# Order of a chunk's edge groups in two spline convolutions: from tile outermost to strip outermost

## The edit

The place of a group in the 128 innermost words of `outer` was tile, strip, side (`j r s`, over all 16 tiles); it becomes strip, round, tile of the round, side (`r n (j s)`). One copy of a bank used to write, for each tile, side and feature, single words 128 words apart, and to read the bank in its own order. It now goes through the features outermost: for each feature it writes 8 words side by side, and reads them from the bank at a step of 64 words (conv 2) or of 32 and 96 words in turn (conv 3). The copy from `py` to `turned` puts the groups back in the old order, by reading `py` at a step, two words at a time. The matmuls, the waits and the number of instructions stay as they are.

```diff
 # second_conv
-    by_round = outer[:, :, :, :].rearrange("p h f (j r s) -> p h r j s f", r=4, s=2)
+    by_round = outer[:, :, :, :].rearrange("p h f (r n e) -> p h r n f e", r=4, n=ROUNDS)
+    group_order = turned[:, :].rearrange("p (a r s) -> p a r s", r=4, s=2)
+    strip_order = py[:, 0:P].rearrange("p (r a s) -> p a r s", r=4, s=2)
 ...
                 for r in range(4):
-                    last = act.activation(by_round[:, half, r, rnd * TR:(rnd + 1) * TR],
-                                          pa[0:K3, r, 0:TR * P].rearrange("p (j s f) -> p j s f", s=2, f=width),
+                    last = act.activation(by_round[:, half, r, rnd].rearrange("p f (j s) -> p f j s", s=2),
+                                          pa[0:K3, r, 0:TR * P].rearrange("p (j s f) -> p f j s", s=2, f=width),
                                           ACT.Copy)
 ...
-                act.activation(turned[:, :], py[:, 0:P], ACT.Copy).then_inc(s_turned, 1)
+                act.activation(group_order, strip_order, ACT.Copy).then_inc(s_turned, 1)
 # third_conv: by_round, group_order, strip_order and the copy to turned as above, and
-                    last = act.activation(by_round[:, half, r, rnd * TR:(rnd + 1) * TR],
-                                          pa[0:K3, r, 0:TR * P].rearrange("p (j e s f) -> p e j s f", e=REP, s=2, f=F)[:, 0],
+                    last = act.activation(by_round[:, half, r, rnd].rearrange("p f (j s) -> p f j s", s=2),
+                                          pa[0:K3, r, 0:TR * P].rearrange("p (j e s f) -> p e f j s", e=REP, s=2, f=F)[:, 0],
                                           ACT.Copy)
```

## What the kernel has to compute

```python
def spline_conv(x, row, col, basis, idx, W, b):     # W: [K, Fin, Fout], K = 125
    z = jnp.einsum('ni,kio->nko', x, W).reshape(N * K, Fout)
    gathered = z[col[:, None] * K + idx]
    msg = jnp.einsum('es,eso->eo', basis, gathered)  # 8 of the 125 basis values are not zero
    out = jax.ops.segment_sum(msg, row, num_segments=N)
    deg = jax.ops.segment_sum(jnp.ones_like(msg[:, 0]), row, num_segments=N)
    return out / jnp.maximum(deg, 1.0)[:, None] + b
...
h = jax.nn.elu(spline_conv(h, row, col, basis, idx, stn2_w, stn2_b))       # conv 2, 64 features
...
new_pseudo = jnp.clip(pseudo + t[col] - t[row], 0.0, 1.0)
basis2, idx2 = spline_basis(new_pseudo)
return spline_conv(x, row, col, basis2, idx2, conv_w, conv_b)              # conv 3, 32 features
```

## Baseline

| | us |
|---|---|
| median of 3 executions | 12097.25 |
| lowest, highest | 12094.28, 12111.25 |
| profiled execution, its own time | 12105.2 |
| span of its profile | 12103.4 |
| conv 2 copies (L1577), first to last | 3880.3 to 7316.5 |
| conv 3 copies (L2060), first to last | 7515.6 to 9503.4 |

### Profiler output for the unedited kernel

How to read it: one execution, slowest core, us unless ns; L and a number is a source line. 1 busy time by engine, 2 the same in 40 slices (tenths; PEclk the granted TensorE clock), 3 DMA queues, 4 the chain that set the end, 5 groups by cost and what they waited for, 6 DMA issues and landing times. The chain is left out here.

```text
span 12103.4 us, 398706 instructions
## 1 busy us (share of the span) xinstructions
PE 8598.6 (71%) x143295; PEld 7655.5 (63%) x143296; DVE 8423.1 (70%) x18167; ACT 5748.5 (47%) x11114; POOL 7069.6 (58%) x6843
## 2 busy tenths in 40 slices
PE   7666666664663666666667775888888688888888
PEld 7566556563442555555556664777777578787876
DVE  5577777775883555555556663888888588888887
ACT  0000000001442666666667773677777466666665
POOL 0377777775336777777765511777777344444343
PEclk6555555555555888888889996999999777887787
DMA  1133333322002333333321111222222244444433
GB/s 37 25 73 67 67 67 68 68 68 36 6 6 57 110 105 105 105 105 110 107 85 57 50 49 27 62 62 60 61 60 61 61 127 129 127 129 127 128 128 97
DMA packets 825217, 932.41 MB, mean 77 GB/s; under 512 B 336761, under 2 KB 581965, under 8 KB 824631
## 3 DMA queue, kind: packets, MB, share of 16 engines
q1 hardware_dynamic: 641300, 726.75, 21.4%
q0 software_dynamic: 183840, 204.63, 6.4%
HBM read 610.58 MB, written 134.61 MB: 62 GB/s over the span
## 5 line engine op out<-in xcount | busy, mean ns | idle before, releaser
L1577 ACT ACTIVATE c_products<-c_pa 125x512 f32<-125x512 f32 x2368 | 2219.0, 1094 | 1323.6 <-PE c_pa L1621 1318.7
L765 POOL DMA_INDIRECT edges_by_rank<-rank_stage,rank_idx x1568 | 1815.7, 1158 | 504.9 <-issue 477.3
L1452 POOL DMA_INDIRECT c_near_ranked<-h_rows,c_idx x1568 | 1780.2, 1135 | 477.7 <-issue 477.7
L1621 PE MATMUL c_pa<-c_near_apart,c_basis 32*125 32x128 f32 x18944 | 756.9, 300 | 1307.5 <-ACT c_products L1577 755.9
L1901 POOL DMA_INDIRECT edges_b<-c_send_rows,c_send_idx x1184 | 1321.6, 1116 | 450.9 <-issue 347.8
L1621 PEld LDWEIGHTS c_pa<-c_near_apart,c_basis 32*125 32x125 f32 x18944 | 650.9, 200 | 1441.7 <-issue 1441.7
L2548 PE MATMUL acc_mi_mo<-msg,hot_e 128*128 128x32 bf16 x11328 | 1380.0, 190 | 128.4 <-DVE hot_e L2427 120.4
L2060 ACT ACTIVATE c_products<-c_pa 125x256 f32<-125x256 f32 x2368 | 1171.5, 651 | 608.9 <-PE c_pa L2143 607.6
L289 PE MATMUL acc_s<-hot_col,hot_row 128*123 128x78 f16 x3136 | 757.2, 410 | 949.2 <-ACT start_table L721 834.2
L1631 PE MATMUL c_py<-c_products,c_weights 125*64 125x128 f32 x18944 | 1391.0, 309 | 0.0
L2548 PE MATMUL acc_mi_mo<-msg_rest,hot_e 128*128 128x32 bf16 x11328 | 1357.1, 181 | 0.0
(11 more groups left out here) (406 smaller groups left out, 22286.2 us busy)
## 6 DMA issues: line engine op xcount, KB each, us to landing
own_d<-hparts SPq DMA_DIRECT2D x1888, 96.0 KB
rows<-local_rows SPq DMA_DIRECT2D x472, 256.0 KB, 3.9
hi_rows_in<-hi_rows SPq DMA_DIRECT2D x392, 256.0 KB
c_dst_rows_in<-dst_rows SPq DMA_DIRECT2D x148, 512.0 KB
near_by_rank<-c_near_ranked SPq DMA_DIRECT2D x98, 768.0 KB
rows_both<-hi_rows SPq DMA_DIRECT2D x196, 196.0 KB
near_h<-c_near_h SPq DMA_DIRECT2D x74, 512.0 KB
c_near<-near_h SPq DMA_DIRECT2D x148, 256.0 KB
```

What stands on the lines that cost most here:

```text
L765: pool.indirect_dma_start(g.ranked, bass.IndirectOffsetOnAxis(idx[:, r, q:q + 1], 0), stage[:, r, q, :], None, bounds_check=last_rank, oob ...
L1452: pool.indirect_dma_start(near[:, b, q, :], None, g.h1_rows, bass.IndirectOffsetOnAxis(idx[:, b, q:q + 1], 0), bounds_check=last_node, oob ...
L1577: last = act.activation(by_round[:, half, r, rnd * TR:(rnd + 1) * TR], pa[0:K3, r, 0:TR * P].rearrange("p (j s f) -> p j s f", s=2, f=widt ...
L1621: last = pe.matmul(pa[0:K3, r, j * P:(j + 1) * P], basis[at, q // HALF, q % HALF, :], apart[at, q // HALF, q % HALF, :, :], start=True, st ...
```

## Measured

Faster: a run takes 3.2% less time than it did.

The changed kernel takes 11716.32 us (median of 8 executions, 11698.9 to 11721.24) against 12100.89 us for the kernel before (8 executions, 12094.28 to 12118.64, taken beside it): ratio 0.9678, 95% interval 0.9667 to 0.9688. It is 385 us faster.

A forecast was written before the change was run, and what follows sets the result against it. Late conv 2 was taken as bound by ACT and PE's loop over four banks, early conv 2 and conv 3 by POOL. 12097 - 250 - 20, some lost to waits, gave about 11850 us, between 11785 and 12030.

The forecast's parts named there:

- The price of the walk: ACT's copies of 512 words: 1098 ns writing 128 words apart, 590 writing in a row; reading at a step looks cheap.
- The rival: ACT's stepped reads cost more than single-word writes, 1250 ns a copy, adding about 120 us, 12220; slower by over 0.2%: 0.09.
- No gain while POOL fetches: Early conv 2: gives nothing, as POOL's fetches and other DMAs fill most of the time and do not depend on ACT.
- the term for late conv 2: Conv 2 behind the fetches: 20.5 us a chunk falls to about 15, saving 5 us on each of 50 chunks, 250 us.
- Which engine ends the round: Late conv 2: copies fall to about 8 us a chunk, then PE ends the round at 14 us, about 15 with handovers.
- The allowance for waits: Whole kernel: some of the 250 and 20 us saved is lost to waits on DVE and POOL, giving about 11850 us.
- Conv 3: POOL's sends nearly without a gap; only 49.9 us in 1600 waiting for indices, and little else, recoverable: 20 us.

## Review

### Why the prediction was right in its direction and wrong in its size

**The main cause.** ACT copies each bank of outer products from PSUM into a layout where consecutive words lie 128 words apart. The kernel before wrote them one word at a time, at 1098 ns for 512 words; the change writes 8 in a row and takes 603 ns. That pays where ACT's copies and PE's matmuls took turns over the same four banks, in conv 2 after its last neighbour fetch: 54 chunks at 20.5 us became 54 at 14.5, 326 of the 385 us; from there DVE sets the pace of the loop. With the layout changed but single words written, the copy took 1090 ns and the kernel 12114.74 us beside 12113.25: the layout alone does nothing. With conv 2 alone changed the kernel took 11778.38 us, so 335 us are conv 2's.

**The price of the walk: right.** The prediction took the copy down to the 590 ns of a plain one, from a copy that wrote in a row and from a DVE instruction that read its bank at a step without a visible cost. It measured 603 ns. A plain copy of a bank on 126 partitions took 597 ns, so the stepped read costs at most about 6 ns. The rival, a stepped read dearer than the single-word writes (1250 ns), did not come.

**Why writes in a row are cheap: two words are enough.** With two words side by side, in the old layout and with the plain copy to `turned`, the copy took 627 ns and the kernel 11740.1 us, 373 us less than the kernel before. So it is not a price for each jump. The Trainium skill, "SBUF — State Buffer", Specifications (TRN2), says that SBUF has 16-byte lines and that at least two accesses to a line are needed for full bandwidth. By that rule two words suffice, and the run agrees but for 24 ns in 603. That the line is the cause was not tried: no run here shows how long a line is. The same page says of PSUM that its lines are 8 bytes. A penalty on ACT's reads at a step of 64 words does not show here: 603 ns against 597.

**No gain while POOL fetches: right.** The prediction said that early conv 2 would give nothing, because POOL issues 32 fetches for each pair of chunks without a gap. It gave 4 us of 2417. POOL's fetches there hardly moved: busy 1486.8 us and 397.6 us between them before (3880 to 5900 us), and after the change:

```profile
L1454 POOL DMA_INDIRECT c_near_ranked<-h_rows,c_idx x1308 | 1486.4, 1136 | 398.5 <-issue 398.5
```

The 618 us that ACT saved there turned into waits. With every second fetch left out, all 148 chunks ran at 20.5 us with the old copies and at 14.55 us with the new ones, and the difference between the two grew from 385 to 922 us. So the full fetches hold back 537 us that the shorter copies could give, more than the 385 that they do give.

**The step that failed: the term for late conv 2, "5 us on each of the 50 chunks, 250 us".** The prediction let PE end the round once the copies were short, put PE's chunk at 15 us, and counted 50 chunks behind the fetches. The stretch gave 326 us: 54 chunks fell from 20.48 us (1106 / 54) to 14.44 (780 / 54). Three parts of the term were too small, 76 us together:

- The number of chunks. It was taken from the loop bounds, 49 pairs behind fetches and 50 chunks left. The fetches run ahead of the chunks, so at the last one 54 chunks are still to do. That is 4 chunks at 6 us, 24 us.
- The chunk after. It took 14.44 us and not 15, which is 28 us on 50 chunks. That the 15 came so close is in part luck, because it was worked out for the wrong engine and from two sizes whose errors partly cancel. The two large groups of matmuls were read as 14 us; after the change they take 12.6 (359.2 and 207.1 us over the 44.8 chunks between 6250 and 6900 us). The rows of before held bursts of 32 matmuls that took 3.50 us in place of 1.97, at a granted clock of 0.52, hidden while ACT copied; the mean clock of the stretch was 0.92 before and 0.99 after. Against that, folds, node sums and waits were put at 1 us a chunk and come to 1.8. PE is busy 13.2 us a chunk (712.21 / 54) and waits for the rest.
- The rounding. 20.48 less 15 is 5.48, and it went into the sum as 5. That is another 24 us.

**Which engine ends the round: wrong.** It is DVE, not PE. In the late stretch after the change DVE waits for no other engine, and its own chain takes 29.11 us for a pair of chunks, 14.55 each, which is the pace of the stretch. With only half of the words copied (389 ns a copy) the kernel took 11728.72 us beside 12113.25, no faster than the change. PE's waits for ACT, 24.8 us in 600, vanished, its waits for DVE grew from 28.8 to 43.1, and the pace stayed. The trace of before already held this bound: in 1000 us DVE waited 295.7 for PE, and the other 704.3 over 48.7 chunks are 14.5 us a chunk. The prediction never worked out DVE's chunk; it allowed only for some loss to waits on it.

**The allowance for waits.** The terms add up to 11827 us, and 23 us were added back for waits on DVE and POOL. No such loss came on top of the 14.44 us. With the 76 us of late conv 2, the 26 that conv 3 gave beyond its 20, the 4 of early conv 2 and 10 in stretches that the change does not touch, this is the whole distance between the 247 us forecast and the 386 between the two profiles.

**Conv 3: right in kind, 46 us in place of 20.** POOL's sends run through it nearly without a gap in both kernels. On the page before, the group of those sends was busy 1321.6 us, with 450.9 idle, of which 347.8 was issue. On the page after (L1905) it is busy 1304.2 us, with 422.0 idle, of which 350.4 is issue. Busy time fell by 17 us and the idle time that is not issue from 103 to 72, 49 us together; POOL's other fetches there were busy 5 us longer (168.5 and 173.4). That is about the 46 us. The forecast took only the wait for the indices as recoverable, and within a stretch in the middle that wait did not shrink (55 us before and 60 after in 1600, the fetches of `own` included). It counted neither the shorter sends nor the waits outside that stretch. That POOL holds conv 3 was argued from these rows and not tried by a run.

**The range.** Its low end, 11785 us, is 69 us above the time. The terms mis-sized all lay on one side, and the range was open mostly to the other: 65 us below the forecast and 180 above it.

### What to carry to other kernels

Look at what a copy's innermost dimension writes: if single fp32 words go to far apart places, let the walk write two or more side by side and read PSUM at a step instead; here that took a copy from 1098 to 603 ns, and two words (627 ns) were nearly as good as eight, without a new layout. Price the gain only where the copy ends the round, and count the rounds from the trace (where the other stream's last instruction stands) rather than from loop bounds. For the new bound, work out the chunk of every engine in the loop and take the longest: the length of a stretch, less what that engine waited in it for others, over the chunks in it. Here that gave 14.5 us for DVE from the trace of before, and 14.44 were measured. For PE take its undisturbed bursts, since a mean from the waiting kernel holds bursts at a lower clock that vanish with the waits.

### What the runs showed of the hardware that was not expected

- An ACT copy that wrote single words 128 words apart cost 1.73 ns a word ((1094 - 651) / 256, over the whole trace before), and 0.86 ns with 8 in a row ((603 - 384) / 256). A run of two words costs 0.89 ((627 - 398) / 256). The step is between one word and two.
- ACT reading a PSUM bank at a step of 64 words took 603 ns for 512 words, against 597 for a plain read.
- TensorE's granted clock in late conv 2 was 0.92 of full speed while PE waited 278 us in 1000 for ACT. It was 0.99 while it waited 58 in 650, and 0.95 when the copy was halved and PE's single waits grew longer (up to 3.3 us for DVE's basis, as against 1.9).
